# Waits moved, a first load cut in two, and products on constants ahead of the first rows, in a transformer layer with routed experts

### Which function is being tuned?

```python
x = L0_attn_x                                   # (4, 1024, 256) f32
x = x + attn(layernorm(x), q_w, k_w, v_w, o_w)  # 16 heads of 16, ALiBi, causal
x = x + ffn(layernorm(x), ...)
# attn: softmax(q k^T / 4 - slope_h * |i - j|, causal) v, then @ o_w
# ffn: each token goes to e = argmax(x @ centroids.T), one of 8 experts:
#      x + sigmoid(x . centroid[e]) * (relu(xln[e] @ w1[e] + b1[e]) @ w2[e] + b2[e])
```

### Which lines change?

On SP, the first x chunk comes as two loads of two row tiles; the load of chunk 5 of x is issued before the first group of query and key parts and not behind the stores of chunk 2; and the flags for the weights of experts 0 to 3 are raised before the loads of experts 4 to 7 are issued and not behind them. On VectorE and GpSimd, the statistics of the first chunk go in two halves, and VectorE copies one of the two transposed halves. VectorE waits for the stores of all parts in step 4 of the first group and not ahead of it. On TensorE, twelve products on constants, whose results nothing reads, stand at the start, and the first transposes go by row tile. On GpSimd a drain follows each scatter of the loop but the last.

```diff
--- before.py
+++ after.py
@@ -352,6 +352,7 @@
         const_in = sem("const_in")
         apart = sem("apart")
         fill = sem("fill")
+        ones_s = sem("ones_s")
         tab_ready, tab_sb = sem("tab_ready"), sem("tab_sb")
 
         x_got = [sem(f"x_got{f}") for f in range(2)]
@@ -359,6 +360,10 @@
         var_s = sem("var_s")
         rstd_s = sem("rstd_s")
         xn_s = sem("xn_s")
+        x_half_got, stats_half, var_half, rstd_half = (sem("x_half_got"), sem("stats_half"), sem("var_half"),
+                                                       sem("rstd_half"))
+        row_s = sem("row_s")
+        xt_half_sb = sem("xt_half_sb")
         xt_ready = sem("xt_ready")
         xt_sb = sem("xt_sb")
         qk_ready = sem("qk_ready")
@@ -574,7 +579,9 @@
                 src = x_rows[bass.ds(b * L + f * HALF, HALF), :].rearrange("(t p) d -> p t d", p=P)
                 sp.dma_start(x_in[:, f], src).then_inc(x_got[f], 16)
 
-            load_x(0, 0)
+            head = x_rows[0:HALF, :].rearrange("(t p) d -> p t d", p=P)
+            sp.dma_start(x_in[:, 0, 0:2], head[:, 0:2]).then_inc(x_half_got, 16)
+            sp.dma_start(x_in[:, 0, 2:TC], head[:, 2:TC]).then_inc(x_got[0], 16)
             sp.dma_start(identF[:, :], ident).then_inc(ident_in, 16)
             for i, w in enumerate((wq, wk, wv)):
                 sp.dma_start(wqkv[:, i], w.rearrange("(c p) n -> p c n", p=P)).then_inc(weights_in, 16)
@@ -608,11 +615,13 @@
 
             def chunk(b, f):
 
-                if b < B - 1:
-                    sp.wait_ge(xn_s, 2 * b + f + 1)
+                k = 2 * b + f
+                if b < B - 1 and k != 3:
+                    sp.wait_ge(xn_s, k + 1)
                     load_x(b + 1, f)
-                k = 2 * b + f
                 if k == 2:
+                    sp.wait_ge(xn_s, k + 2)
+                    load_x(b + 1, 1)
                     for g in range(2):
                         sp.wait_ge(parts_out[g], 64)
                     load_group(0, 0)
@@ -679,6 +688,9 @@
             load_weights(2)
             sp.wait_ge(st_ready, 24 * (NG - 1))
             load_weights(3)
+            for e in range(FIRST + 1):
+                sp.wait_ge(w_in[e], 32)
+                sp.sem_inc(w_ready, 1)
             sp.wait_ge(st_ready, 24 * NG)
             load_weights(4)
             sp.wait_ge(pv_s, 12 * NG)
@@ -686,7 +698,7 @@
             load_weights(6)
             sp.wait_ge(ot_ready, 2 * NG)
             load_weights(7)
-            for e in range(E):
+            for e in range(FIRST + 1, E):
                 sp.wait_ge(w_in[e], 32)
                 sp.sem_inc(w_ready, 1)
             sp.wait_ge(out_first_s, 16 * FIRST)
@@ -696,10 +708,10 @@
 
         @block.gpsimd
         def _(pool):
+            pool.memset(onesB[:, :], 1.0).then_inc(ones_s, 1)
             pool.memset(neg_half[:, :], -0.5)
             pool.memset(lists[:, :, :], 0.0)
             pool.memset(ones_rows[:, :], 1.0)
-            pool.memset(onesB[:, :], 1.0)
             pool.memset(centP[:, :, :], 0.0)
             for e in range(E):
                 pool.memset(cumB[:, 0, e:e + 1], float(LIST // P * e))
@@ -755,7 +767,14 @@
                 if k == CH - 3:
                     maxima_parts(0, 0)
 
-            inv_std(0, 1, stats, var_s, rstd_s)
+            pool.wait_ge(stats_half, 2)
+            pool.tensor_scalar(var[:, 0, 0:2], mv[:, 0, 0:2, 1], EPS, None, ALU.add).then_inc(var_half, 1)
+            pool.wait_ge(var_half, 1)
+            pool.tensor_tensor(rstd[:, 0, 0:2], var[:, 0, 0:2], neg_half[:, 0:2], ALU.pow).then_inc(rstd_half, 1)
+            pool.wait_ge(stats, 2)
+            pool.tensor_scalar(var[:, 0, 2:TC], mv[:, 0, 2:TC, 1], EPS, None, ALU.add).then_inc(var_s, 1)
+            pool.wait_ge(var_s, 1)
+            pool.tensor_tensor(rstd[:, 0, 2:TC], var[:, 0, 2:TC], neg_half[:, 2:TC], ALU.pow).then_inc(rstd_s, 1)
             chunks_of(chunk)
             maxima_parts(0, 1)
             pool.wait_ge(v_sb, 2 * CH)
@@ -913,6 +932,8 @@
                     out=out_rows, out_offset=bass.IndirectOffsetOnAxis(ap=ids[:, FIRST + k:FIRST + k + 1], axis=0),
                     in_=yo[:, u, D:2 * D], in_offset=None,
                     bounds_check=TOK - 1, oob_is_err=False).then_inc(out_s[u], 16)
+                if k + 1 < LATE:
+                    pool.drain()
 
 
         @block.scalar
@@ -920,6 +941,10 @@
 
             def copy_xt(k, f):
 
+                if k == 1:
+                    act.wait_ge(xt_ready, 1)
+                    act.copy(xnT[:, f, 0], ps[:, 0, :]).then_inc(xt_sb, 2)
+                    return
                 for c in range(DC):
                     act.wait_ge(xt_ready, 2 * k + c - 1)
                     act.copy(xnT[:, f, c], ps[:, c, :]).then_inc(xt_sb, 1)
@@ -1274,8 +1299,22 @@
                     if k < CH - 2:
                         row_sums(k + 2, (i,))
 
-            row_sums(0)
-            normalise(0)
+            for got, counted, rows in ((x_half_got, stats_half, (0, 1)), (x_got[0], stats, (2, 3))):
+                dve.wait_ge(got, 16)
+                for t in rows:
+                    ins = dve.bn_stats(st6[:, 0, t], x_in[:, 0, t])
+                ins.then_inc(counted, 1)
+                dve.wait_ge(counted, 1)
+                for t in rows:
+                    ins = dve.bn_aggr(mv[:, 0, t], st6[:, 0, t])
+                ins.then_inc(counted, 1)
+            for ready, rows in ((rstd_half, (0, 1)), (rstd_s, (2, 3))):
+                dve.wait_ge(ready, 1)
+                for t in rows:
+                    dve.tensor_scalar(xn[:, 0, t], x_in[:, 0, t], mv[:, 0, t, 0:1], rstd[:, 0, t:t + 1],
+                                      ALU.subtract, ALU.mult).then_inc(row_s if t < TC - 1 else xn_s, 1)
+            dve.wait_ge(xt_ready, 2)
+            dve.tensor_copy(xnT[:, 0, 1], ps[:, 1, :]).then_inc(xt_half_sb, 1)
             chunks_of(chunk)
             dve.wait_ge(max_s, 48)
             dve.tensor_tensor(mx[:, 3], mx[:, 1], mx[:, 2], ALU.max).then_inc(comb_s, 1)
@@ -1284,8 +1323,6 @@
             cent_at = E * (FC + 2 * DC)
             centT = tabT[:, cent_at:cent_at + E * DC].rearrange("p (e c) -> p c e", c=DC)
             dve.tensor_copy(centP[:, :, 0:E], centT).then_inc(cent_s, 1)
-            for f in range(2):
-                dve.wait_ge(parts_out[f], 64 * B)
 
             def residual(j, w):
 
@@ -1344,6 +1381,10 @@
             def group(n, u):
                 two, three, four = (chunk_in(n, stage) for stage in range(1, 4))
                 for s in range(NS):
+                    if n == 0 and s == 4:
+                        for f in range(2):
+                            dve.wait_ge(parts_out[f], 64 * B)
+
                     def between(h):
 
                         for out, at in (((n - 1, 1), OUT_AT[1]), ((n, 0), OUT_AT[0])):
@@ -1563,6 +1604,10 @@
                 return pe.transpose(dst, src, identF[0:rows, 0:rows])
 
 
+            pe.wait_ge(ones_s, 1)
+            for _ in range(12):
+                pe.matmul(ps[:, 6, :], onesB[:, :], onesB[:, :].unsqueeze(1).broadcast_to([P, 4, P]),
+                          start=True, stop=True)
             pe.wait_ge(ident_in, 16)
 
             def turn(k, f):
@@ -1573,7 +1618,16 @@
                         last = transpose(ps[:, c, t * P:(t + 1) * P], xn[:, f, t, c * P:(c + 1) * P])
                     last.then_inc(xt_ready, 1)
 
-            turn(1, 0)
+            for t in range(TC):
+                if t < TC - 1:
+                    pe.wait_ge(row_s, t + 1)
+                else:
+                    pe.wait_ge(xn_s, 1)
+                for c in range(DC):
+                    last = transpose(ps[:, c, t * P:(t + 1) * P], xn[:, 0, t, c * P:(c + 1) * P])
+                    if t == TC - 1:
+                        last.then_inc(xt_ready, 1)
+            pe.wait_ge(xt_half_sb, 1)
             pe.wait_ge(weights_in, 16 * 3)
 
             in_order = ring_jobs()
```

### Where does the old version spend its time?

One profiled execution on the slowest core, in us unless ns is written; L12 is line 12 of the kernel. 1 busy time (PEld: TensorE's weight loads), 2 busy tenths in 40 slices (PEclk: granted clock), 3 DMA queues, 4 the chain that ended last, 5 costly groups with the idle time before them and its releaser, 6 DMA issues.

```text
span 963.9 us, 19110 instructions
## 1 busy us (share of the span) xinstructions
PE 909.5 (94%) x6067; PEld 544.7 (57%) x6068; DVE 637.5 (66%) x2065; ACT 533.1 (55%) x913; POOL 447.9 (46%) x755
## 2 busy tenths in 40 slices
PE   5999999999999999999999999988999999999996
PEld 3645533333443343443433443455799999999995
DVE  4558778888888878888788888537544444444442
ACT  2644566676757656666566567655534444444440
POOL 3534423322238677576667675756422322322321
PEclk9999989999999999999999999999999999999999
DMA  6786754335641861663456432799311111211100
GB/s 208 189 221 164 172 68 58 43 38 68 90 55 15 134 68 38 98 68 62 79 63 82 85 37 71 244 338 276 92 47 50 50 47 45 59 46 34 49 20 1
DMA packets 68014, 88.57 MB, mean 92 GB/s; under 512 B 9899, under 2 KB 52254, under 8 KB 67746
## 3 DMA queue, kind: packets, MB, share of 16 engines
q1 hardware_dynamic: 60836, 71.36, 38.6%
q0 software_dynamic: 4992, 12.61, 4.4%
q10 hardware_dynamic: 2112, 3.68, 1.4%
HBM read 63.88 MB, written 26.10 MB: 93 GB/s over the span
## 4 chain that ended last, share of the span: by engine, by line
PE 78%; DVE 12%; POOL 3%; issue 2%; DMA 2%; SPq 1%; ACT 1%; POOLq 0%; ACTq 0%; DVEq 0%
PE ps L2037 13%; PE ps L1630 13%; PE ps L1670 13%; PE ps L2047 13%; PE ps L1651 10%; DVE ps L1217 5%; PE ps L1907 4%; PE ps L1563 4%; PE ps L1701 2%; DVE mx L1220 2%; DMA arena<-in_L_attn_x_dram 2%; PE ps L1894 2%; PE ps L1973 1%; PE ps L1956 1%; SPq L651 1%
## 5 line engine op out<-in xcount | busy, mean ns | idle before, releaser
L999 ACT ACTIVATE arena<-ps 128x1024 f32<-128x1024 f32 (+3 forms) x384 | 296.0, 813 | 115.3 <-PE ps L1651 113.4
L1217 DVE CUSTOM_DVE_ANT_0 ps<-ps,mask_home 128x512 f32<-128x512 f32 (+3 forms) x512 | 241.0, 513 | 40.6 <-PE ps L1630 36.5
L1630 PE MATMUL ps<-arena 99*128 99x512 bf16 (+3 forms) x768 | 230.5, 332 | 20.7 <-DVE mx L1217 13.4
L1630 PEld LDWEIGHTS ps<-arena 99*128 99x128 bf16 x768 | 73.4, 97 | 210.4 <-DVE mx L1217 86.7
L1651 PE MATMUL ps<-arena 102*128 102x512 bf16 (+3 forms) x768 | 189.4, 328 | 0.1
L1220 DVE TENSOR_REDUCE mx<-ps 128x1 f32<-128x512 f32 x256 | 165.6, 686 | 31.5 <-PE ps L1630 29.6
L1670 PE MATMUL ps<-arena 128*32 128x512 f32 (+3 forms) x1536 | 164.5, 500 | 0.0
L807 POOL TENSOR_SCALAR_AFFINE_SELECT arena<-arena 128x512 f32<-128x512 f32 x128 | 81.5, 637 | 154.6 <-ACT arena L999 153.6
L2037 PEld LDWEIGHTS ps<-arena 128*128 128x128 f32 x1152 | 134.3, 192 | 1.9
L2037 PE MATMUL ps<-arena 128*128 128x128 f32 x1152 | 134.4, 275 | 0.0
L2047 PE MATMUL ps<-arena 128*128 x576 | 130.3, 379 | 0.0
(11 more groups left out here) (205 smaller groups left out, 933.7 us busy)
## 6 DMA issues: line engine op xcount, KB each, us to landing
arena<-qk_parts SPq DMA_DIRECT2D x192, 128.0 KB
arena<-in_L_ffn_w_dram SPq DMA_DIRECT2D x16, 1024.0 KB, 12.6
qk_parts<-arena SPq DMA_DIRECT2D x32, 384.0 KB, 2.9
arena<-in_L_attn_x_dram SPq DMA_DIRECT2D x15, 512.0 KB, 5.3
packed_tokens<-arena SPq DMA_DIRECT2D x5, 1026.0 KB, 9.0
packed_tokens<-arena ACTq DMA_DIRECT2D x3, 1026.0 KB, 7.0
arena<-mrows SPq DMA_DIRECT2D x96, 4.0 KB, 1.8
b2r<-in_L_ffn_b_dram SPq DMA_DIRECT2D x1, 1024.0 KB
```

Source lines behind the costliest of these rows:

```text
L999: act.activation(probs[s % 3][:, 2 * p:2 * p + 2, c:], ps[:, 2 * p:2 * p + 2, c:], ACT.Exp).then_inc(exp_s, 1)
L1217: dve.tensor_tensor_reduce(src, src, maskF[:, HALF - w:], 1.0, LOW, ALU.add, ALU.max, dst).then_inc(max_s, 1)
L1630: pe.matmul(ps[:, score_bank(n, s, h), 0:chunk_cols(s)], q_aug[u][0:KS, t // 4, h, (t % 4) * P:(t % 4 + 1) * P], k_aug[u][0:KS, h, c * HAL ...
```

### What were the times without the change?

| | before |
|---|---|
| time, median of 3 (lowest to highest) | 963.76 us (959.48 to 966.95) |
| profiled execution, time / span | 965.63 us / 963.9 us |
| TensorE (PE) busy | 909.5 us, 94% of the span |
| VectorE (DVE) busy | 637.5 us, 66% |
| ScalarE (ACT) busy | 533.1 us, 55% |
| GpSimd (POOL) busy | 447.9 us, 46% |
| chain that ended last, share of PE | 78% |
| mean granted TensorE clock | 0.991 of full speed |

### What did the forecast say?

The prediction took the kernel to be bound by TensorE, busy 94% of the span but idle at four places. Its terms summed to 15 us, taken as 12.5 us, giving 951 us, from 946 to 958 us.

### Did it help?

The edit saved 1.5% of the run time.

The changed kernel takes 949.0 us (median of 4 runs, 947.57 to 950.27) where the kernel before took 964.59 us in the same comparison (959.48 to 966.95): 15.6 us less, a ratio of 0.9845 with a 95% interval of 0.9802 to 0.9888. The profiled execution took 950.27 us, with a span of 948.5 us and a mean granted clock of 0.995.

What follows compares the result with a forecast made beforehand.

Steps and rivals of the forecast that it cites:

- the drains: GpSimd's drains in the loop over tiles, where TensorE sets the pace and GpSimd mostly waits: nothing gained.
- the weights' flags: TensorE's 2.22 us wait on the sync queue and four slow products after it, spared by earlier flags: 2.5 us.
- The feared opposite: In the tile loop, drains holding GpSimd until scatters land delay gathers: 23 us, 974 us; slower by over 1%: 0.04.
- The head: Kernel start up to the first products: start about 2.5 us earlier, full clock another 2.5; together 5 us.
- The x load and the stores' wait: Around the first group: x loaded earlier, 3.5 us of idle time and clock; VectorE's wait for stores later, 4 us.
- The allowance of 2.5 us for waits close behind: Over the whole kernel: the 15 us sum taken as 12.5 us, since other waits stand close behind.

Runs made afterwards that it cites:

- The new head alone: The kernel before with split first load, statistics and transposes by halves and rows, copies on two engines, products on constants; 958.63 us, ratio 0.9952.

### Why was the prediction right?

The time, 949.0 us, lies in the range of 946 to 958 us and 2 us from the 951 us named, and the direction was right. That it came so near is partly luck: the sum of its terms, 15 us, put the drains at nothing and they brought 5.1 us, and it put the two moved waits at 7.5 us and the weights' flags at 2.5 us, which brought 4.5 us and, by the means of the traces, some 1.5 us.

The main cause of the measured 15.6 us is threefold, and each part was measured by itself. The new head alone on the kernel before gave 4.4 us (958.63 against 963.03 us). The two moved waits alone, the x load ahead of the group's parts and VectorE's later wait for the stores, gave 4.5 us (958.52 against 963.03 us). The drains gave 5.1 us: with them taken out of the changed kernel it took 954.11 us. That is 14.0 us, and what is left of the 15.6 lies inside the intervals (2.1 to 5.6 us for the waits, 2.9 to 6.4 us for the head). It is not a clean sum, though: the new head alone also shortened the stretch with the wait for x, from 58.0 to 55.9 us in the traces, so up to 2.1 us may be counted both with the head and with the waits.

- **The drains, predicted to bring nothing.** They cost nothing in the loop, as forecast: the scatters follow each other every 7.24 us with and without them, and from the loop's first product to the last scatter it takes 262.65 us either way. The step that failed was to look for their effect only in the loop. At the end of the program the sync engine waited 5.3 us before and 0.2 us after; with the drains out it waited 5.3 us again, and with one drain halfway 1.6 us. So GpSimd seems to have had something left to finish at the end of the kernel before, more of it the longer its last drain lay back, and a drain in the loop seems to do it in time that GpSimd has anyway (it waits 4.9 us for each tile's result). What it is, no trace shows; GpSimd's last visible instruction ends at 957.21 us of a span of 963.9 us. The feared opposite, a drain that holds the next gather up (0.7 us on each of 33 tiles, a size that no row gave), did not happen.
- **The weights' flags, predicted at 2.5 us.** The wait of 2.22 us is gone and the first tile starts earlier, but a second one stood right behind it. TensorE's next work needs VectorE, and VectorE waited for a store of packed tokens until 652.83 us. TensorE waited 2.38 us there, and sixteen products behind it took 5.40 us, not 3.72 us. With the flags put back the tile loop started at 683.58 us, with the early flags at 683.30 us, and the times were 949.79 and 949.0 us. In other executions with early flags more of the gain lasted: from the last output projection to the tile loop six traces with them took 42.7 to 46.0 us, 44.4 us in the mean, and four without them 45.5 to 46.2 us, 45.9 us in the mean. So the term was too large for what lasts, 0 to 3 us and 1.5 us in the mean. The step that failed was to take the wait that ended last at one instruction for the only thing in the way of the next.
- **The head, predicted at 5 us.** The start came 2.39 us earlier, as forecast (2.5). The other 2.5 us, for the full clock, did not come from the products on constants: without them the kernel took 949.67 us and the first products for v came 0.21 us later, far inside the spread of 3 us between executions with them. ScalarE's table load of 1.28 us had moved behind its first wait and held TensorE for 2.00 us, and then the sixteen products took 8.80 us. With the load ahead of the wait they started at 8.82 us and took 7.13 us; but in another execution they took 7.10 us behind the full wait of 2.00 us, so the start 1.35 us earlier is shown to come from the load, and the full speed is not. The Trainium skill puts the load itself at about 1,283 ns and, for every switch to a different set of functions, a drain of about 1,380 ns beside it (ScalarE: Activation LUTs, "What ACT_TABLE_LOAD costs"). The trace agrees with the first; for the second it shows the copy starting 0.02 us behind the load, so this first load held the copy up for 1.28 us and no more.
- **The x load and the stores' wait, predicted at 3.5 and 4 us.** The mechanism was right: both waits are gone from the trace, and the two stretches around them, which had clocks of 0.89 and 0.72 in the kernel before, have 1.00. The size was off, 7.5 us for 4.5. The profiled execution before lost 2.00 and 1.36 us to the waits and the rest to the lower clock behind them, and I charged that whole loss to the waits. By themselves they brought 4.5 us, and putting both back in the changed kernel cost 1.4 us by the medians (950.36 against 949.0 us; the two ranges overlap) and 3.6 us in the trace, from the first score product to the first product of probabilities and values. Part of the reason that it costs less there is the new head: with it TensorE stood for 1.43 us at the first wait and not for 2.00 us, and the clock stayed at 1.00, in both kernels that have the new head and the old waits. Why the medians show still less than the trace is open: the trace is of the slowest of the four executions, and the kernel before itself had medians from 962.76 to 964.63 us in the four comparisons, so a difference of 1.4 us between two of them says little.
- **The allowance of 2.5 us for waits close behind** was sound in kind: in the changed kernel's trace the flags' gain was lost in just that way.

### What carries over to other kernels?

Look behind the last instruction of the trace as carefully as between them: here 5.1 of 15.6 us lay after the last scatter had been issued, and a drain in the slack of a loop took them away. A wait that ends last hides those that end just before it, so ask of each removed wait what its engine needs next and when that comes. What the clock adds to an idle time of TensorE comes and goes, so it should be read from more than one execution.

### What did the runs show of the hardware?

- **Drains on GpSimd in the loop shorten the program's end.** From the start of the last scatter to the end of the span it took 7.7 us in the four traces without drains, 2.6 us in those with 35, and 4.0 us with one halfway.
- **Like idle times do not give like clocks.** Six kernels with the same head had the same idle time of 2.00 us ahead of the first projection product, and the sixteen products behind it took 8.80, 7.10, 10.12, 8.74, 8.68 and 10.02 us. Behind a wait of 1.77 us for GpSimd, at 624 us in the one and 626 us in the other, the clock fell to 0.50 in the kernel with the early table load and stayed at 1.00 in the changed kernel. The two levels seen are 0.50 and 1.00 (1.2 and 2.4 GHz). The Trainium skill tells of a kernel whose TensorE waits for transfers, longer than in the waits here, and falls back to the half clock at each of them (TensorE: Matmul & The Clock Gate, "HAM oscillation"). The shorter waits of these runs do so only in part of the executions.
- **The record of the clock does not always show a slow start.** The kernel before has a granted clock of 1.00 from 12 to 17 us, though its sixteen products there took 9.53 us. The kernel without the products on constants has a granted clock of 1.00 from 10 to 20 us, and its sixteen products took 8.84 us, where 7.03 us is usual:

```profile
10.00:20.00 10.00, 9.67 (x21) 4.67 (x22) 5.21 (x16) 3.78 (x8) 3.59 (x4) 1.00 0.86 233
```

In the changed kernel, whose products took 8.80 us, the record does show 0.50 from 12 to 14 us.

- **A first table load can land on either side of a wait.** With nearly the same source, it started at 0.82 us before and at 8.14 us after. TensorE's wait for the copies was 0.78 us with the load early and 2.00 us with the load behind the wait, so that was worth 1.2 us of TensorE's time.
